# Decoder layer with a mixture of experts: the list of expert blocks made in two parts, and the fills of the regions spread over the expert stage

## The diff under test

The list is made in two parts. The first 96 blocks are those that are full by the counts after 58 tiles: `list_first`, cut into small pieces, runs on VectorE inside steps 62 and 63, TensorE turns the result in step 64, and SyncE may then load these blocks. The rest of the list (`list_rest`, with rounding by a large constant in place of the sum over TensorE) is made by VectorE within the pairs 1 to 9 of the expert stage, turned by TensorE in pair 11 and copied in pair 13. Of the 16 region fills each is now issued by ScalarE, in every second pair of the first 32; SyncE waits for all of them before block 96. The spare region is filled by one DMA in place of 16. The first 32 pairs of the expert stage are unrolled, before 16.

```diff
+FIRST = 96
+LIST_AT = TILES - 2
+MAGIC = 1.5 * 2.0 ** 23
...
-            for j in range(2 * RING):
+            for j in range(2 * E):
                 body(j, j % RING)
-            with eng.Fori(2, PAIRS // RING) as r:
+            with eng.Fori(2 * E // RING, PAIRS // RING) as r:
...
-            for b in range(SPARE):
-                sp.dma_start(sent[DUMMY + b * P:DUMMY + (b + 1) * P, :], A["c_fill"][(E + b) * P:(E + b + 1) * P, :].bitcast(F32)).then_inc(S["zeroed"], 16)
-            sp.wait_ge(S["zeroed"], 16 * SPARE)
-            sp.wait_ge(S["t_tail"], 1)
-            for e in range(0, E // 2, 2):
-                fill_tail(sp, e)
-            sp.wait_ge(S["f_sent"], 32 * TILES)
-            sp.wait_ge(S["t_table"], 1)
-
+            sp.dma_start(sent[DUMMY:ROWS, :], A["c_fill"][E * P:, :].bitcast(F32)).then_inc(S["zeroed"], 16)
             def load(j, u):
                 both = sp.value_load(entry(0, j), min_val=0, max_val=PLACES * PLACES - 1)
                 for a, r in enumerate((both % PLACES, both // PLACES)):
                     sp.dma_start(rows_in[:, u, a, :], sent[bass.ds(r * P, P), :]).then_inc(S[f"e_in{u}"], 16)
 
 
+            sp.wait_ge(S["t_table"], 1)
+            sp.wait_ge(S["f_sent"], 32 * (LIST_AT - SKEW["ffn"]))
             for j in range(RING):
-                if j < E // 2:
-                    sp.wait_ge(S[f"tail{j}"], 32)
                 load(j, j)
-                if E // 2 + 2 * j < E:
-                    fill_tail(sp, E // 2 + 2 * j)
-            with sp.Fori(1, PAIRS // RING) as r:
+            for r in range(1, 3):
+                for u in range(RING):
+                    sp.wait_ge(S[f"e_out{u}"], r * 32)
+                    load(r * RING + u, u)
+            with sp.Fori(3, FIRST // 2 // RING) as r:
+                for u in range(RING):
+                    sp.wait_ge(S[f"e_out{u}"], r * 32)
+                    load(r * RING + u, u)
+            sp.wait_ge(S["f_sent"], 32 * TILES)
+            sp.wait_ge(S["t_filled"], 16 * E)
+            sp.wait_ge(S["t_table"], 2)
+            sp.wait_ge(S["zeroed"], 16)
+            with sp.Fori(FIRST // 2 // RING, PAIRS // RING) as r:
...
+                if isinstance(i, int) and i == LIST_AT + 2:
+                    pe.wait_ge(S["f_base"], b_f)
+                    rows_of(1, FIRST)
+                    pe.wait_ge(S["t_table"], 1)
...
+            def rows_of(part, blocks):
+
+                pe.wait_ge(S["t_offsets"], part)
+                for r in range(2):
+                    mm = pe.transpose(M3[0:1, 2 * P + r * PAIRS:2 * P + r * PAIRS + blocks // 2], entries[0:blocks // 2, r:r + 1], ident[0:blocks // 2, 0:blocks // 2])
+                mm.then_inc(S["t_rows"], 1)
+
             steps_of(pe, step)
-
-
-            pe.wait_ge(S["t_full"], 1)
-            pe.matmul(M3[:, 0:E], tri[:, 1, :], full[:], start=True, stop=True).then_inc(S["t_blocks"], 1)
-            pe.wait_ge(S["t_offsets"], 1)
-            for r in range(2):
-                mm = pe.transpose(M2[0:1, r * PAIRS:(r + 1) * PAIRS], entries[0:PAIRS, r:r + 1], ident[0:PAIRS, 0:PAIRS])
-            mm.then_inc(S["t_rows"], 1)
...
+                if static and j == 11:
+                    rows_of(2, BLOCKS - FIRST)
+                if static and j == 15:
+                    pe.wait_ge(S["t_table"], 2)
...
-            act.wait_ge(S["t_tail"], 1)
-            for e in range(1, E, 2):
-                fill_tail(act, e)
-
             def pair(j, u):
                 static = isinstance(j, int)
+                if static and j == 1:
+                    act.wait_ge(S["t_tail"], 1)
+                if static and j < 2 * E and j % 2 == 1:
+                    fill_tail(act, j // 2)
...
+            def summed_up(sums, n):
+
+                for k, by in enumerate((1, 2, 4, 8)):
+                    dve.wait_ge(S["t_step"], n + k)
+                    nc.vector.tensor_tensor(sums[:, (k + 1) % 2, E:], sums[:, k % 2, E:], sums[:, k % 2, E - by:2 * E - by], ALU.add).then_inc(S["t_step"], 1)
+
+            def list_first(p):
+
+                if p == 0:
+                    dve.wait_ge(S["f_base"], LIST_AT - SKEW["ffn"])
+                    nc.vector.tensor_tensor(count[:], base[:], base0, ALU.subtract).then_inc(S["t_step"], 1)
+                if p == 1:
+                    dve.wait_ge(S["t_step"], 1)
+                    nc.vector.tensor_scalar(blocks[:], count[:], 1.0 / P, (0.5 - P / 2) / P, ALU.mult, ALU.add).then_inc(S["t_step"], 1)
+                if p == 2:
+                    dve.wait_ge(S["t_step"], 2)
+                    nc.vector.tensor_scalar(ends[:, 0, E:], blocks[:], MAGIC, MAGIC, ALU.add, ALU.subtract).then_inc(S["t_step"], 1)
+                if p == 3:
+                    dve.wait_ge(S["t_step"], 3)
+                    nc.vector.tensor_scalar(weight[:], ends[:, 0, E:], -1.0, float(REGION // P), ALU.mult, ALU.add).then_inc(S["t_step"], 1)
+                    summed_up(ends, 4)
+                if p == 4:
+                    dve.wait_ge(S["t_step"], 8)
+                    nc.vector.tensor_tensor(past[:], block_no.rearrange("p (t a) -> p t a", a=1).to_broadcast([P, 2, E]), ends[:, 0:1, E:].to_broadcast([P, 2, E]), ALU.is_ge).then_inc(S["t_step"], 1)
+                if p == 5:
+                    dve.wait_ge(S["t_step"], 9)
...
+                if p == 10:
+                    dve.wait_ge(S["t_rows"], 1)
+                    nc.vector.tensor_copy(table[:, :, 0:FIRST // 2], M3[0:1, 2 * P:2 * P + 2 * PAIRS].rearrange("p (r j) -> p r j", j=PAIRS)[:, :, 0:FIRST // 2]).then_inc(S["t_table"], 1)
+
+            def list_some(at, i):
+
+                if isinstance(i, int) and LIST_AT <= i < LIST_AT + 2:
+                    list_first(5 * (i - LIST_AT) + at)
+                if isinstance(i, int) and i == LIST_AT + 2 and at == 0:
+                    list_first(10)
...
+            def list_rest(p):
+
+                if p == 0:
+                    nc.vector.tensor_scalar(clipped[:], ends[:, 0, :], float(FIRST), None, ALU.min).then_inc(S["t_step"], 1)
+                    nc.vector.tensor_tensor(count[:], base[:], base0, ALU.subtract).then_inc(S["t_step"], 1)
+                if p == 1:
+                    dve.wait_ge(S["t_step"], 17)
+                    nc.vector.tensor_tensor(taken[:, 0:E], clipped[:, E:], clipped[:, E - 1:2 * E - 1], ALU.subtract).then_inc(S["t_step"], 1)
...
+                if p == 9:
+                    dve.wait_ge(S["t_rows"], 2)
+                    nc.vector.tensor_copy(table[:, :, FIRST // 2:], M3[0:1, 2 * P:2 * P + 2 * PAIRS].rearrange("p (r j) -> p r j", j=PAIRS)[:, :, 0:(BLOCKS - FIRST) // 2]).then_inc(S["t_table"], 1)
...
                     nc.vector.tensor_scalar(nmax_s[:], rowmax[:], minus_sink[:], None, ALU.min).then_inc(S["s_max"], 1)
+                list_some(0, i)
                 if runs("cross", i):
...
-            link(nc.vector.tensor_tensor(count[:], base[:], base0, ALU.subtract))
-            nc.vector.tensor_scalar(full[:], count[:], step_no, None, ALU.is_gt).then_inc(S["t_full"], 1)
-            dve.wait_ge(S["t_blocks"], 1)
-            link(nc.vector.tensor_copy(ends[:, 0, E:], M3[:, 0:E]))
-            back_by, cur = 1, 0
-            while back_by < E:
-                link(nc.vector.tensor_tensor(ends[:, 1 - cur, E:], ends[:, cur, E:], ends[:, cur, E - back_by:2 * E - back_by], ALU.add))
-                back_by, cur = 2 * back_by, 1 - cur
-            assert cur == 0
...
+                if static and 0 <= j - 1 < 9:
+                    list_rest(j - 1)
+                if static and j == 13:
+                    list_rest(9)
```

More of the change, by code:

```diff
@@ L60 @@
 AHEAD = 4
-CONSTANTS = 15
+CONSTANTS = 17
 EARLY = 6
@@ L163, in decoder_program @@
         GATE = sb("GATE", [P, TILES, 2])
-        count = sb("count", [P, E]); full = sb("full", [P, E], F16)
-        ends = sb("ends", [P, 2, 2 * E])
+        count = sb("count", [P, E]); blocks = sb("blocks", [P, E])
+        ends = sb("ends", [P, 2, 2 * E]); ends_b = sb("ends_b", [P, 2, 2 * E])
+        clipped = sb("clipped", [P, 2 * E]); taken = sb("taken", [P, E + 1]); weight = sb("weight", [P, E])
         past = sb("past", [P, 2, E]); of = sb("of", [P, 2]); at = sb("at", [P, 2])
-        region_at = sb("region_at", [P, 2]); entries = sb("entries", [P, 2]); table = sb("table", [1, 2, PAIRS], I32)
+        entries = sb("entries", [P, 2]); table = sb("table", [1, 2, PAIRS], I32)
         tail = sb("tail", [1, E], I32)
@@ L188, in decoder_program @@
             f_dn_ps f_done
-            t_step t_full t_blocks t_offsets t_rows t_table t_tail w_half e_xT_ps e_xT e_gu_ps e_th e_g e_h e_hT_ps e_hT e_y_ps e_y
+            t_step t_offsets t_rows t_table t_tail t_filled w_half e_xT_ps e_xT e_gu_ps e_th e_g e_h e_hT_ps e_hT e_y_ps e_y
             g_gate g_sum g_done g_out""".split()
@@ L194, in decoder_program @@
             S[f"e_out{u}"] = sem(f"e_out{u}")
-        for n in range(E // 2):
-            S[f"tail{n}"] = sem(f"tail{n}")
-        assert E // 2 <= RING
```

(67 more changed lines are left out.)

## The computation

```python
x = x + attn(layernorm(x))                  # 8 heads, window of 32, sink
x = x + xattn(layernorm(x), ctx, ctx)       # 16 heads over 120 context rows
x = x + ffn(layernorm(x))                   # below

logits = x @ router_w.T                     # 16 experts
top_vals, top_idx = top_k(logits, 2)
gates = sigmoid(top_vals)
for the two chosen experts e of each token:
    gate, up = split(x @ gate_up_w[e])      # 128 -> 2 x 128
    moe += gates * ((silu(gate) * up) @ down_w[e])
out = moe + shared expert (128 -> 256 -> 128)
```

## The kernel as it stood

| | |
|---|---|
| median of 3 runs | 1076.19 us (1075.87 to 1079.67) |
| the profiled execution's own time | 1078.68 us |
| its span in the trace | 1076.8 us |
| busy over the span | TensorE 87%, VectorE 77%, ScalarE 66%, GpSimd 58% |
| granted TensorE clock, 810 to 826 us | 0.77 |
| granted TensorE clock, 826 to 852 us | 0.55 |
| GpSimd's indirect writes of results, 144 | 138.0 us busy, mean 959 ns |
| last of them starts | 1032.35 us |

### One profiled run, no edit

The page is one execution under the profiler, slowest core; times in us unless marked ns, Lnnn a source line. Parts: engine busy times, 40 slices in busy tenths (PEclk is TensorE's granted clock), DMA queues, the critical chain, the costliest instruction groups (busy, mean ns, idle before and its releaser), DMA issues. The chain is left out here.

```text
span 1076.8 us, 38788 instructions
## 1 busy us (share of the span) xinstructions
PE 941.9 (87%) x11305; PEld 697.0 (65%) x11306; DVE 826.0 (77%) x2431; ACT 705.5 (66%) x2203; POOL 629.8 (58%) x1238
## 2 busy tenths in 40 slices
PE   3799999999999999999999999999995689888800
PEld 2466777677777777777777777777764456566600
DVE  2379999899989998999899988998785245445448
ACT  3487788888887888778887887788651244444400
POOL 1246666666666666666666566666453277777730
PEclk9999999999999999999999999999897799999955
DMA  5000000000000000000000000000020333333359
GB/s 182 9 14 22 25 20 23 19 24 19 24 19 24 19 24 19 24 19 24 19 22 22 24 19 22 22 22 19 15 58 26 96 103 105 103 103 106 97 181 311
DMA packets 69218, 55.20 MB, mean 51 GB/s; under 512 B 10432, under 2 KB 63424, under 8 KB 69184
## 3 DMA queue, kind: packets, MB, share of 16 engines
q1 hardware_dynamic: 50944, 31.58, 10.3%
q0 software_dynamic: 8704, 17.91, 5.1%
q10 hardware_dynamic: 9536, 5.30, 1.7%
HBM read 32.66 MB, written 24.20 MB: 53 GB/s over the span
## 5 line engine op out<-in xcount | busy, mean ns | idle before, releaser
L1026 POOL DMA_INDIRECT made_rows<-rows_out,rows_in x144 | 138.0, 959 | 64.7 <-issue 37.8
L1012 POOL DMA_INDIRECT sent_rows<-rows_sent,row_i x128 | 130.9, 1023 | 60.9 <-issue 59.5
L768 DVE TENSOR_TENSOR z_x<-PS,max_x 128x960 f32<-128x960 f32 x128 | 147.5, 1152 | 7.6
L761 DVE TENSOR_REDUCE max_x<-PS 128x8 f32<-128x960 f32 x128 | 147.2, 1150 | 4.5 <-PE PS L362 4.4
L374 PE MATMUL PS<-pack_first,z_x 128*120 128x128 f32 x1024 | 148.3, 278 | 2.1 <-DVE z_x L768 2.1
L602 ACT ACTIVATE e_x<-PS 120x512 f32<-120x512 f32 x256 | 141.6, 615 | 6.3 <-PE PS L374 6.0
L362 PE MATMUL PS<-k_x,q_x 32*128 32x480 f32 x512 | 139.3, 620 | 0.0
L598 ACT ACTIVATE xn_ln<-X,shift_ln,rstd_ln 128x128 f32 (+1 forms) x192 | 91.4, 525 | 69.5 <-POOL shift_ln L978 69.5
L1003 POOL TENSOR_TENSOR k_x<-kp_x,pack_first 128x480 f32<-128x480 f32 x64 | 63.4, 991 | 117.6 <-ACT kp_x L656 117.6
L975 POOL TENSOR_TENSOR rstd_ln<-var_ln,minus_half 128x1 f32<-128x1 f32 x192 | 106.6, 555 | 29.9 <-POOL var_ln L972 28.9
L374 PEld LDWEIGHTS PS<-pack_first,z_x 128*120 128x120 f32 x1024 | 114.7, 139 | 5.0 <-DVE z_x L768 2.2
(11 more groups left out here) (151 smaller groups left out, 2228.1 us busy)
## 6 DMA issues: line engine op xcount, KB each, us to landing
rows_in<-sent_rows SPq DMA_DIRECT2D x144, 64.5 KB
back<-made_rows SPq DMA_DIRECT2D x32, 256.0 KB, 5.2
X<-x SPq DMA_DIRECT2D x64, 64.0 KB, 1.8
out<-X ACTq DMA_DIRECT2D x32, 128.0 KB, 5.3
ctx_now<-ctx SPq DMA_DIRECT2D x64, 60.0 KB, 1.8
made_rows<-rows_out,rows_in POOLq DMA_INDIRECT x144, 2.3
w_up<-gate_up SPq DMA_DIRECT2D x1, 2048.0 KB, 7.9
sent_rows<-rows_sent,row_i POOLq DMA_INDIRECT x128, 2.4
```

Source lines behind the costliest of these rows:

```text
L761: nc.vector.tensor_reduce(max_x[:, 8 * half:8 * half + 8], SC[1 - half][:, :, 0:4 * SK].rearrange("p b (h k) -> p b h k", k=SK), AX.X, ALU ...
L768: nc.vector.tensor_tensor(z_x[:, part, :].rearrange("p (b h) k -> p b h k", b=2), SC[1 - half][:, :, 0:4 * SK].rearrange("p b (h k) -> p b ...
L1012: nc.gpsimd.indirect_dma_start(sent[:, :], bass.IndirectOffsetOnAxis(row_i[:, s:s + 1], 0), rows_sent[:, s, :], None).then_inc(S["f_sent"] ...
L1026: nc.gpsimd.indirect_dma_start(made[:, :], bass.IndirectOffsetOnAxis(rows_in[:, u, a, D:W].bitcast(U32), 0), rows_out[:, u, a, :], None).t ...
```

## On the chip

The edit saved 0.63% of the run time.

The changed kernel takes 1070.89 us (median of 7 runs, 1067.88 to 1072.71) where the kernel before took 1076.79 us (median of 7): a ratio of 0.9937, 95% interval 0.9918 to 0.9957, so 0.63% or 5.9 us faster. The profiled execution took 1067.88 us, with a span of 1065.9 us, against 1078.68 us and 1076.8 us.

The account below looks back on a forecast made before the run. The prediction took GpSimd's indirect writes to bound the expert stage, so the end moves with the first write. 9.6 us saved less 1.5 and 1.0 lost gave 7.1 us: 1069.0 us, range 1064.5 to 1074.5.

Parts of the forecast that it names:

- 9.6 us for this: Between the loop's last residual and the first transpose: early list and landed loads shorten 10.0 us to about 0.4, 9.6 saved.
- without a break: Expert stage: GpSimd's indirect writes follow each other from the first on, 1.27 us each, 144 taking 182 us.
- 1.5 us lost in the steps: Steps 62 and 63: some 16 small VectorE operations, 1.7 us a step against 1.3 free, plus TensorE round trip; 1.5 lost.
- 1.0 us for them: Expert stage: 16 fills mostly hide in ScalarE's 1.07 us idle; with the rest of the list on VectorE, 1.0 us lost.
- its strongest case for a slower kernel: 32 unrolled pairs: each fill delays its pair by 1.2 us, 16 give back 19 us: 1088 us; slower by over 0.5%: 0.08.
- the 12.0 us from the first transpose to the first write: Start of the expert stage, from first transpose to first indirect write: stays at 12.0 us, no gain counted.

## Review

### Why the prediction was right in size, and which of its terms were off

**Main cause.** The change is faster by 0.63% (1076.8 to 1070.9 us) since the first result is written earlier. The expert stage runs at the pace of GpSimd's 144 indirect writes, one each 1.26 us, so the end follows the first of them. Before, nothing could be written until the list of blocks was made and the first block loaded (TensorE transposed its rows 9.98 us after the last residual of the loop) and ScalarE had issued its fills. With the list made three steps earlier and the fills moved behind the start TensorE transposes the first rows 0.10 us after that residual, and ScalarE copies them after 0.80 us instead of 10.68. The prediction took 9.6 us for this, with 0.4 us left to the first transpose, and 9.9 us were measured. That the writes set the pace was right as well: from the first to the last they took 181.84 us before and 180.54 to 180.73 us after. They were not quite "without a break" before: at the entry of the loop of pairs the kernel had two gaps, 1.2 us in sum over the usual 0.30 us each. The changed kernel has at most 0.2 us of them in its three traces. With TensorE's turn of the list moved two steps later, which leaves the expert stage as it is, they were there again (1.2 us), so it isn't shown that the change removes them.

**What the prediction didn't see: the seam had two ends.** It named the fills among what happens in the 10 us, but took these as one stretch that goes away with the list. In fact ScalarE was issuing eight fills over the same time and was free only at 840.2 us, while the first rows were transposed at 839.76. With the early list but the fills in their old burst, ScalarE's first copy still came 10.40 us after the residual and the kernel was 0.44% slower than before (1082.5 against 1077.6 us; 2.1 us of the 4.9 are the slower steps, and 3.2 us of the rest lay, in its trace, ahead of the first tile's residual, in code that wasn't changed). With the fills spread but the list late, the copy came after 8.48 us and the kernel was 0.29% faster (1075.4 us). Only both together gave the 10 us. The term came out right since the change does both, and not by the prediction's reason.

**The list inside the steps was sized too small.** The prediction counted 1.5 us lost in the steps, from the 1.3 us that VectorE has free in one. Measured, the steps 62 to 67 grew from 59.8 to 62.3, 63.5 and 63.9 us, so by 2.5 to 4.1 us. Two parts are known. VectorE's pieces cost 0.9 us in step 62 and 0.6 to 0.8 us in step 63, although by its busy share most of them had room: each piece stands in front of work that TensorE needs in the same step. TensorE, which shows no wait in these steps of the kernel before, waits for VectorE for 0.37 us in the first and for 0.24 and 0.47 us in the second. The other part is TensorE's stop of 0.99 us in step 64, where it waits for VectorE to copy the list out of a PSUM bank. It costs 1.0 us by itself (10.83 us for the step in place of 9.79). In three of the five traces that have the stop (two of the changed kernel's three, and that with a fill in each of 16 pairs) the granted clock fell to its lower level, 1.2 GHz, 1 to 2 us behind it, for 3.4 us twice and for 10 us once, so that the step took 11.97, 12.00 and 14.68 us. With the turn moved two steps later, where TensorE needn't wait for the copy, step 64 took 9.59 us and the clock held; but step 66 took 0.7 to 0.9 us more, so that 0.8 us were left of the gain against the trace in which the clock held. That the stop makes the clock fall is likely and not shown, with none of three traces without it to set against the three of five. The page "TensorE: Matmul & The Clock Gate" of the Trainium skill says in its Part 1, The HAM clock gate, of the warm-up at a kernel's start that it is "run-variable": the same kernel had different numbers of matmuls at the low clock. Here the same is seen late in a kernel: three traces of the changed kernel have a mean clock of 1.00, 0.89 and 0.89 over the same 16 us.

**The fills and the rest of the list cost nothing.** The prediction counted 1.0 us for them, and its strongest case for a slower kernel had each fill delay its pair by 1.2 us, 19 us in all. Spread out, a fill occupies ScalarE's queue for 0.53 us, and falls into the 1.07 us in which it waits for TensorE. GpSimd never had to wait more than its own 0.3 us between two writes in the first trace. Even a fill in each of the first 16 pairs gave gaps of only 1.6 us in sum, all at the entry of the loop, where the kernel before had 1.2 us.

**The sum.** From step 62 on, the three traces of the changed kernel are 10.1, 8.5 and 7.9 us shorter than the one trace before: 9.9 us at the seam, 0.5 to 0.7 between copy and first write, 1.1 to 1.3 between the writes and 0.3 to 0.9 behind them, less the 2.5 to 4.1 us in the steps. The medians say 5.9, 5.1 and 7.2 us. The first two traces overstate the gain: the execution traced before took 1.9 us more than the median of its kernel, and the first one traced after 3.0 us less than that of its own. In the latter the clock held in steps 61 and 64, and in the other two traces of the changed kernel it fell in both. From step 62 on the traces still show some 2 us more than the medians; with one trace of the kernel before, whether that is chance stays open. The predicted 7.1 us is so the sum of a term that was 0.3 us too small, one that was 1 to 2.6 us too small as a cost, one that was 1 us too large, and of 2.1 to 2.7 us of small gains that it put at nothing: it held the 12.0 us from the first transpose to the first write fixed (11.3 to 11.5 measured), and counted nothing between the writes and behind them. That these errors cancel as far as they do is luck.

### What to carry to other kernels

Before you take a stretch of waiting for the cost of one chain, list what every engine does in it: here two chains, a list and a burst of DMA issues, ended within 0.5 us of each other, and removing either alone gave 2.2 us of gain in the one case and 4.9 us of loss in the other (2.1 us of it explained by the edit), both together 5 to 7 us. Small work can be hidden in front of a seam and behind it, but its place counts more than the idle share of its engine: behind the seam 16 DMA issues vanished in ScalarE's waits, while ahead of it one hand-over that made TensorE stop for 1 us cost 1 us always and up to 5 us where the clock fell behind it. Look for a place where nothing waits for its buffer, and count what moves with it: here the stop was gone, and the step to which the hand-over and the loads moved took 0.7 to 0.9 us more. And before a difference of 1 us between two traces is given to a change, compare the stretches that the change doesn't touch: here they varied by 5 us.

### What the runs showed of the hardware

- TensorE's clock: in a stretch in which TensorE was busy for some 95% of the time, a stop of 0.99 to 1.00 us, with one of 0.3 to 0.5 us ahead of it by 2 us, was followed by the lower clock in three of five traces (0.50, for 3.4, 3.4 and 10 us); without the stop, in none of three.
- The clock at the start: between 40 and 80 us, with TensorE busy for 35.9 of the 40 us in every trace, the mean granted clock was 1.00 in three traces, 0.96 in three and 0.91 in two; the first residual then started at 79.1 to 79.8, 80.3 to 80.7, and 83.1 to 83.2 us.
- Issuing DMAs: a fill issued by ScalarE alone occupied its queue for 0.53 us; eight in a row, while SyncE issued as well, took 9.33 us, so 1.2 us each. The price of one in a burst overstates what one costs by itself.
